# Attention in a two-layer network: the value products of the last step issued before the second pair's scores, and three quarters of the maxima's products after them

## The diff under test

The value products of the step before are issued between the first quarter of the pieces and the second pair's scores, and the second quarter of the pieces joins the third and fourth after those scores. No instruction is added, dropped or resized; ScalarE's and VectorE's programs are the same.

```diff
                         scores(it, n, 0)
                         for u in places[0]:
                             piece(it + 1, u)
-                        scores(it, n, 1)
-                        for u in places[1]:
-                            piece(it + 1, u)
                         if n:
                             values(it, n - 1)
                         elif it:
                             values(it - 1, len(STEPS) - 1)
-                        for u in places[2] + places[3]:
+                        scores(it, n, 1)
+                        for u in places[1] + places[2] + places[3]:
                             piece(it + 1, u)
                         if chunk and kt == 1:
                             turned(chunk - 1)
```

## The program it belongs to

```python
q, k, v = proj(Wq), proj(Wk), proj(Wv)          # (2, 16, 2048, 16)
q, k = _apply_rope(q, cos, sin), _apply_rope(k, cos, sin)
scores = einsum('bhqd,bhkd->bhqk', q, k) * HEAD_DIM ** -0.5
scores = where(causal, scores, -inf)
attn = softmax(scores, axis=-1)
out = einsum('bhqk,bhkd->bhqd', attn, v)
return einsum('bsd,ed->bse', out.transpose(0, 2, 1, 3).reshape(B, S, D), Wo)
```

## The kernel as it stood

| what | value |
|---|---|
| time, median of 3 | 13310.27 us |
| profiled execution: its own time, its span | 13299.16 us, 13297.4 us |
| score loop, groups 0 to 6 (with pieces) | 12150 to 12906 us of the span |
| score loop, group 7 (no pieces) | 12906 to 12994 us of the span |
| piece products (L2495) | 1,120 |
| exponentials (L2597) | 640 |

### Its profile

The page is one execution under the profiler, slowest core; times in us unless marked ns, Lnnn a source line. Parts: engine busy times, 40 slices in busy tenths (PEclk is TensorE's granted clock), DMA queues, the critical chain, the costliest instruction groups (busy, mean ns, idle before and its releaser), DMA issues. The chain is left out here.

```text
span 13297.4 us, 219906 instructions
## 1 busy us (share of the span) xinstructions
PE 5863.1 (44%) x53022; PEld 4357.3 (33%) x53022; DVE 9979.3 (75%) x54545; ACT 8357.6 (63%) x42480; POOL 109.4 (1%) x180
## 2 busy tenths in 40 slices
PE   7222222222222222222222222222247977878998
PEld 6222222222222222222222222222234546753335
DVE  3777777777777777777777777777764947858874
ACT  4666666666666666666666666666653723253665
POOL 0000000000000000000000000000000100000000
PEclk8555555555555555555555555555557978988999
DMA  1100000000100010000100010001000000001100
GB/s 48 20 14 14 14 18 15 14 14 14 20 14 14 14 20 14 14 14 14 20 14 14 14 20 14 14 14 19 15 10 11 1 12 16 1 28 54 30 23 21
DMA packets 339428, 227.36 MB, mean 17 GB/s; under 512 B 27650, under 2 KB 324171, under 8 KB 337872
## 3 DMA queue, kind: packets, MB, share of 16 engines
q1 hardware_dynamic: 338128, 213.30, 7.6%
HBM read 187.41 MB, written 25.43 MB: 16 GB/s over the span
## 5 line engine op out<-in xcount | busy, mean ns | idle before, releaser
L526 PE MATMUL scan_p_car<-scan_hs,scan_mean_mat 32*32 32x2 f32 x16392 | 574.7, 197 | 6842.2 <-DVE scan_hb L653 6829.2
L526 PEld LDWEIGHTS scan_p_car<-scan_hs,scan_mean_mat 32*32 32x32 f32 x16392 | 398.7, 134 | 7021.1 <-DVE scan_hb L653 7008.0
L571 ACT ACTIVATE scan_act_ps<-scan_act_ps 128x64 f32<-128x64 f32 (+1 forms) x8193 | 1642.1, 200 | 64.6
L571 ACT ACTIVATE scan_act_ps<-scan_r 128x64 f32<-128x64 f32 x2048 | 466.2, 228 | 1874.9 <-DVE scan_r L650 1874.9
L553 PE MATMUL scan_p_y<-scan_c_masked,scan_hb 128*64 128x4 f32 x16384 | 1234.2, 253 | 0.0
L531 PE MATMUL scan_p_car<-scan_eps_row,ones 1*128 1x3 f32 x4102 | 1197.8, 360 | 38.9 <-DMA scan_a_log<-L_attn_a_A_log 38.7
L571 ACT ACTIVATE scan_cm<-scan_dl,scan_s 128x64 f32<-128x64 f32 x2049 | 712.2, 348 | 728.0 <-DVE scan_s L676 728.0
L650 DVE TENSOR_TENSOR scan_c<-scan_V,scan_cm 128x64 f32<-128x64 f32 x4096 | 739.0, 222 | 468.4 <-ACT scan_cm L571 423.9
L553 PEld LDWEIGHTS scan_p_y<-scan_c_masked,scan_hb 128*64 128x64 f32 x16384 | 1055.4, 216 | 34.2
L531 PEld LDWEIGHTS scan_p_car<-scan_eps_row,ones 1*128 1x128 f32 x4102 | 1020.3, 308 | 71.5 <-DMA scan_a_log<-L_attn_a_A_log 39.1
L653 DVE SCALAR_TENSOR_TENSOR scan_uw<-scan_w,scan_rsq 128x64 f32<-128x64 f32 x2048 | 462.8, 226 | 657.9 <-ACT scan_rsq L571 652.4
(11 more groups left out here) (453 smaller groups left out, 17671.9 us busy)
## 6 DMA issues: line engine op xcount, KB each, us to landing
scan_step_in<-scan_scratch SPq DMA_DIRECT2D x520, 256.0 KB, 6.1
qk_scratch<-qkv_parts SPq DMA_DIRECT2D x32, 384.0 KB, 2.5
attn_qT<-qk_scratch SPq DMA_DIRECT2D x192, 64.0 KB, 2.2
attn_kT<-qk_scratch SPq DMA_DIRECT2D x192, 64.0 KB, 2.2
scan_scratch<-prep_dts SPq DMA_DIRECT2D x32, 256.0 KB, 2.1
x<-L_attn_a_x SPq DMA_DIRECT2D x1, 4096.0 KB
out<-x SPq DMA_DIRECT2D x1, 4096.0 KB
filter_taps<-c_kT SPq DMA_DIRECT2D x1, 2048.0 KB
```

The costliest lines, as they stand in the source:

```text
L526: last = nc.tensor.matmul(p_car[slot][rows, 0:2], mean_mat[rows, :], hs[rows, :], start=False, stop=True)
L571: nc.scalar.activation(dst, src, func, **kw).then_inc(counts[par]["act"], 1)
```

## Expected

The prediction took the attention loop, 844 us of 13310, as bound by TensorE's stream and VectorE's maxima, coupled by three PSUM banks. It added 42 us (full steps) and 16 (10 ring, 6 other), sum 58, and wrote 13365 us, range 13310 to 13415.

## Timing with the edit

New time over old: 1.0061, so slower.

The kernel became slower: 13386.43 us (median of three runs, 13383.08 to 13397.71) against 13310.27; the ratio is 1.0061, with a 95% interval of 1.0038 to 1.0084.

What follows compares the result with a forecast made beforehand.

Steps and rivals of the forecast that it cites:

- a stall of 0.35 us before the fifth piece: Full steps with pieces: TensorE waits for the second piece's bank; 0.25 us more for 168 steps, 42 us.
- a ring in the group without pieces: Last group: second exponential, values, second scores and next second exponential take 2.6 us against 2.2; 24 x 0.4 = 10 us.
- The handovers: Last group without pieces: passing work between engines, put at 0.25 us of the 2.6 us step.
- The 2.2 us: Last group before the change: mean step, taken as 88/40, against which 2.6 us was set.
- some 6 us in the other steps: Steps other than the 168 full ones and the last group's 24: some 6 us more.
- The way to the other side: Full steps: late pieces keep VectorE fed through the next scores, idle 0.2 us less in 168 steps; 13285 us, faster 0.09.

Runs made afterwards that it cites:

- the second part alone: Against the changed kernel, the second quarter of the pieces goes back between the value products and the second scores, which stay behind the value products: 13356.01 us, ratio 1.0036.

## Looking back

### Why the prediction was right in sign and size, and where its terms were off

**The main cause: bunched pieces.** In a full step (512 queries) TensorE sends about five score products, called pieces, whose row maxima VectorE takes; they go over three PSUM banks in turn, and a bank is free again when VectorE has read it. The change sends three pieces in a row, one score pair (the scores of two heads), then two pieces, and then nothing for VectorE during the value products and a score pair. With only this bunching, and the second scores still ahead of the value products, the kernel took 13362.78 us against 13303.1 of its chip, +60 us; the loss lay wholly in the seven groups that have such pieces (810.3 us from first to last piece, against 755.1). With VectorE's maxima halved in width the same bunching cost 19 us (13282.75 against 13263.49). So most of it is the time that VectorE holds a bank: 0.57 us a piece on average (with its other work in the stretch counted in), of which the fifth piece needs two to have passed. The whole change measured +76 us, ratio 1.0061 (1.0038 to 1.0084).

**Forecast: a full step would grow from the 2.90 us of one step, read as running without a stall, by a stall of 0.35 us before the fifth piece, taken as 0.25 on average; 42 us over 168 steps.** The mechanism and the growth held: the mean distance between value products' starts in those steps went from 3.03 to 3.29 us, 168 x 0.26 = 44 us, and TensorE waits for VectorE's banks. That the number fits so well is partly luck. The distances between TensorE's starts give an estimate (a distance, less what the instruction ahead leaves where nothing is waited for, is the wait of the instruction behind): a mean full step waited for banks 0.16 us already before the change, which the one step read did not show, and 0.41 us after it, 0.25 us more. The forecast had the wait before at nothing and the wait after too small, and the difference came out. And not all of the wait stands before pieces: the transposes that turn finished sums use the same three banks, a term that the sum put at nothing, and wait 9 of the 44 us.

**Forecast: a ring in the group without pieces, 2.6 us a step against 2.2, so 10 us for 24 wide steps.** The ring (exponential, value products, second scores, next exponential) was right, and its sum nearly: 2.71 us a wide step, with TensorE waiting 0.68 us and ScalarE 0.78 us in each. The handovers, set at 0.25 us, came to 0.34. The 2.2 us was 88 us divided by 40 steps, but that stretch of the trace holds 44, a mean of 2.0 over wide and narrow ones; that 2.2 lies near the 2.18 us that the wide steps did take is luck. They lost 0.53 us each, 13 us. With the value products first and the pieces not bunched, the part of the loop behind the last piece grew by 22.0 us, as in the changed kernel; with the pieces bunched and the scores first, by 0.2.

**Forecast: some 6 us in the other steps.** This is the term that was mis-sized most; they lost some 29 us: the narrow diagonal steps of the last group 8.5 us, the diagonal steps among the pieces 13, and the last four steps of the seven groups, without pieces, 7 us. For the diagonal steps among the pieces either part of the change is enough: 8 us with the bunching alone, 9 with the value products first alone. And with the value products first and no bunching a full step took 3.12 us, so the value products' place costs something in steps with pieces too: by the distances between starts they waited 22 us more there than before, the pieces no more. Some 10 of these 22 us stand where a chunk of queries opens and the value products wait for ScalarE's copy of the finished sums; the others are the ring's. In the changed kernel, where value products in these steps waited some 5 us more than before, the wait for banks covers most of this. The forecast of 58 us (which would make 13368 us; 13365 was written) was short of the measured 76, and of the 85 us that the loop lost in the traces, in this term above all and hardly in the full steps'.

**The way to the other side,** that late pieces keep VectorE fed while the value products run, didn't happen; VectorE's idle time grew: its work went from 640 to 643 us in a stretch that went from 756 to 820. The gap without pieces had grown by a score pair, from 1.0 to 1.4 us.

**How the waits read.** The waits of the weight loads tell the opposite of what happened: those of the pieces (L2495) on VectorE fell from 252 us to 132, and those of the scores (L2515) on ScalarE rose from 12 to 186, in the seven groups with pieces. Most of this idle time is the 0.84 us a step in which TensorE streams the value products and no load is needed; the first instruction behind them gives it its name, a piece before and a score product after. The matmul's own waits (27 us for banks after, 4 before) point the right way.

The Trainium skill says on its page "Perfetto Trace Analysis", section "Optimizing Tensor Performance", that independent matmul groups should rotate through different PSUM banks, so that the emptying of one overlaps the next group's matmuls. The trace agrees with a condition: the pieces rotate over three banks in either order, and the overlap held for the most part as long as pieces were spread (0.16 us of waits a full step, by the estimate above, and none in the step of 2.90 us), and less so with five in a bunch (0.41 us).

### What to carry to other kernels

In a producer loop over a few banks, look at the spacing of the consumer's work, not only at its sum: with k banks, piece n waits for piece n - k, so here a burst longer than the three banks stalled the producer, and the gap behind it starved the consumer. Count every user of the banks: the transposes of the finished sums, behind three pieces in a row, waited some 0.4 us each time in the groups with pieces. Before an instruction is moved ahead of another that feeds the next engine, draw the ring that it closes, and add its durations: here 0.97 us of exponential, 1.0 of value products, 0.4 of scores and the handovers made 2.71 us, unseen while other work filled it and bare where that ran out. And compare a ring's length with the steps of the same shape, not with a mean over all; and read a stall from the mean of many steps, not from one that has none.

### What the runs showed that was not expected

The two parts of the change don't add: 55.2 us for the bunching and 25.6 for the value products' place, in the groups with pieces, made 62.4 together. Both delay the same instructions, so that one wait partly covers the other: value products in these groups waited 22 us longer than before with the second part alone, and some 5 us longer with both, by the distances between starts. Part of those 22 us has another source than the ring: 10 us stand where a chunk of queries opens, and there the value products wait for ScalarE's copy of the finished sums (7.4 us, 20 times, among TensorE's waits; none before). And a cut of VectorE's time for the maximum of a 512-wide piece by more than a third (0.685 to 0.42 us) made the old order only 31 us faster (13263.49 against 13294.31 of the kernel before on the same chip): its full step went from 3.03 to 2.89 us, near the 2.90 us of the step that ran without a stall. That is all that there was to gain in these steps: of the 26 us that pieces waited there in the kernel before, 3 were left.
